# Mask and row sums of the first self-attention moved from TensorE to VectorE and ScalarE

## The edit

For this attention alone (`masked_late=True`) the mask product is left out, and each head's score product starts its own sum. VectorE does, for each head, one `tensor_tensor_reduce`: it adds mask and scores, negates the result into `expo`, and keeps the row's minimum in `negmax`. ScalarE does, for each head, one exponential with scale -1 and `negmax` as bias, which also sums each row into `sums`. The values lose their column of ones; the reciprocal is taken of `sums`. The signal `ones_set` is gone.

```diff
     def tensor(self, pe, t, u, k, before_mix=None):
...
-            nc.tensor.matmul(bank, g.ident_b[0:P, 0:P], self.mask[:].rearrange("p a b -> p (a b)"),
-                             start=True, stop=False, skip_group_check=True)
+            late = self.masked_late
+            if not late:
+                nc.tensor.matmul(bank, g.ident_b[0:P, 0:P], self.mask[:].rearrange("p a b -> p (a b)"),
+                                 start=True, stop=False, skip_group_check=True)
             for h in range(GH):
                 last = nc.tensor.matmul(bank[:, h * P:(h + 1) * P], self.query(u, self.head(k, h)),
-                                        self.key(t, u, self.head(k, h)), start=False, stop=(h == GH - 1),
+                                        self.key(t, u, self.head(k, h)), start=late, stop=(late or h == GH - 1),
                                         skip_group_check=True)
...
     def scalar(self, act, t, u, k):
...
-            nc.scalar.activation(part, part, ACT.Exp).then_inc(s["exps"], 1)
+            if self.masked_late:
+                for h in range(GH):
+                    last = nc.scalar.activation(part[:, h, :], part[:, h, :], ACT.Exp, scale=-1.0,
+                                                bias=self.negmax[:, k % 2, h:h + 1],
+                                                accum_out=self.sums[:, n % (LAG + 1), h:h + 1])
+                last.then_inc(s["exps"], 1)
...
     def vector(self, dve, t, u, k):
...
+            if self.masked_late:
+                wait_from(dve, s["turned_probs"], n - 1)
+                for h in range(GH):
+                    last = nc.vector.tensor_tensor_reduce(
+                        out=self.expo[:, k % 2, h, :], in0=bank[:, h, :], in1=self.mask[:, h, :], scale=-1.0,
+                        scalar=-NEG, op0=ALU.add, op1=ALU.min, accum_out=self.negmax[:, k % 2, h:h + 1])
+                last.then_inc(s["shifted"], 1)
+        if at and not self.masked_late:
             nc.vector.tensor_reduce(self.negmax[:, k % 2, :], bank, AX_X, ALU.max, negate=True)\
                 .then_inc(s["max_taken"], 1)
...
-            nc.vector.reciprocal(self.over_sum[:, kk % 2, :], bank[:, :, self.dv - 1]).then_inc(s["inverse"], 1)
+            wide = self.dv if self.masked_late else self.dv - 1
+            sums = self.sums[:, n % (LAG + 1), :] if self.masked_late else bank[:, :, wide]
+            nc.vector.reciprocal(self.over_sum[:, kk % 2, :], sums).then_inc(s["inverse"], 1)
...
 def wide_attention(nc, g, w, sb):
...
-    v = sb("a0_v", [P, 2, H, DH + 1])
+    v = sb("a0_v", [P, 2, H, DH])
...
-            nc, g, s, sb, "a0", H, DH + 1, g.mask_q,
+            nc, g, s, sb, "a0", H, DH, g.mask_q, masked_late=True,
...
-            nc.gpsimd.memset(v[:, :, :, DH:DH + 1], 1.0).then_inc(s["ones_set"], 1)
-            pool.wait_ge(s["ones_set"], 1)
             kernel.taps_of_states(pool)
```

More of the change, by code:

```diff
@@ L306, with __init__ @@
 class Attention:
-    def __init__(self, nc, g, s, sb, name, H, dv, mask, head, query, key, value, out):
-        self.nc, self.g, self.s = nc, g, s
+    def __init__(self, nc, g, s, sb, name, H, dv, mask, head, query, key, value, out, masked_late=False):
+        self.nc, self.g, self.s, self.masked_late = nc, g, s, masked_late
         self.groups, self.dv, self.mask = H // GH, dv, mask
@@ L316, in __init__ @@
         self.negmax, self.over_sum = sb(f"{name}_negmax", [P, 2, GH]), sb(f"{name}_over_sum", [P, 2, GH])
+        self.sums = sb(f"{name}_row_sums", [P, LAG + 1, GH])
     def before(self, t, u, k, lag):
@@ L371, in scalar @@
             part = self.expo[:, k % 2, :, :]
-            nc.scalar.activation(part, part, ACT.Exp).then_inc(s["exps"], 1)
+            if self.masked_late:
[4 more added lines that the diff above has]
+                last.then_inc(s["exps"], 1)
+            else:
+                nc.scalar.activation(part, part, ACT.Exp).then_inc(s["exps"], 1)
         at = self.before(t, u, k, LAG - 1)
@@ L400, in vector @@
             bank = g.ps[0:P, 4 + kk % 2, 0:GH * self.dv].rearrange("p (h d) -> p h d", h=GH)
-            nc.vector.reciprocal(self.over_sum[:, kk % 2, :], bank[:, :, self.dv - 1]).then_inc(s["inverse"], 1)
+            wide = self.dv if self.masked_late else self.dv - 1
+            sums = self.sums[:, n % (LAG + 1), :] if self.masked_late else bank[:, :, wide]
+            nc.vector.reciprocal(self.over_sum[:, kk % 2, :], sums).then_inc(s["inverse"], 1)
             dve.wait_ge(s["inverse"], n + 1)
-            nc.vector.tensor_tensor(self.out(tt, kk), bank[:, :, 0:self.dv - 1],
-                                    over(self.over_sum[:, kk % 2, :], self.dv - 1), ALU.mult)\
-                .then_inc(s["mixed_kept"], 1)
+            nc.vector.tensor_tensor(self.out(tt, kk), bank[:, :, 0:wide], over(self.over_sum[:, kk % 2, :], wide),
+                                    ALU.mult).then_inc(s["mixed_kept"], 1)
     def drain(self, slot, eng):
@@ L554, in wide_attention @@
     rows_of = lambda h: slice(DH * (h % 2), DH * (h % 2) + DH)
-    with stage(nc, "a0", "ones_set", "q", "k", "v", "q_kept", "k_kept", "v_kept", "on_turned", "onT_kept",
+    with stage(nc, "a0", "q", "k", "v", "q_kept", "k_kept", "v_kept", "on_turned", "onT_kept",
                "projected", "added", *ATTEND, *StateKernel.SIGNALS) as (block, s):
@@ L623, in tile @@
                 a.tensor(pe, t, u, 3, turn_before)
-            pe.wait_ge(s["ones_set"], 1)
             features(0, wq, "q")
@@ L682, in _ @@
             keep_queries(0, 0)
-            act.wait_ge(s["ones_set"], 1)
             keep_values(0, 0)
@@ L720, in tile @@
                 a.vector(dve, t, u, 3)
-            dve.wait_ge(s["ones_set"], 1)
             keep_keys(0, 0)
```

## The computation

```python
def _L0_attn_ref(x, Wq, Wk, Wv, Wo, bo):          # x: layer-normed, (32, 56, 128)
    q = split_heads(x @ Wq)                       # 16 heads of 64
    k = split_heads(x @ Wk)
    v = split_heads(x @ Wv)
    scores = jnp.einsum('bhid,bhjd->bhij', q * beta, k)
    mask_value = -jnp.finfo(scores.dtype).max
    causal = jnp.triu(jnp.ones((n, n), dtype=bool), k=1)
    scores = jnp.where(causal, mask_value, scores)
    attn = jax.nn.softmax(scores, axis=-1)
    out = jnp.einsum('bhij,bhjd->bhid', attn, v)
    ...
x = x + _L0_attn_ref(_layernorm(x, axis=-1), ...)
```

## The kernel as it stood

| | |
|---|---|
| time, median of 3 executions | 2645.18 us (2643.08 to 2750.37) |
| profiled execution, span of the slowest core | 2642.5 us |
| TensorE, VectorE, ScalarE, GpSimd busy | 2087.8, 1704.3, 994.6, 821.5 us |
| stretch 200 to 260 us (in the first self-attention): TensorE, VectorE, ScalarE busy | 60.00, 29.53, 20.52 us |
| the same stretch: granted TensorE clock | 1.00 |
| last output projection of this attention starts | 335.1 us |

### Profiler output for the unedited kernel

The page is one execution under the profiler, slowest core; times in us unless marked ns, Lnnn a source line. Parts: engine busy times, 40 slices in busy tenths (PEclk is TensorE's granted clock), DMA queues, the critical chain, the costliest instruction groups (busy, mean ns, idle before and its releaser), DMA issues. The chain is left out here.

```text
span 2642.5 us, 29826 instructions; the slowest of 8 cores (2598.5 to 2642.5 us)
## 1 busy us (share of the span) xinstructions
PE 2087.8 (79%) x10586; PEld 1573.5 (60%) x10586; DVE 1704.3 (64%) x2289; ACT 994.6 (38%) x1756; POOL 821.5 (31%) x734
## 2 busy tenths in 40 slices
PE   5999919999889997768889889889857645425777
PEld 4888819898777776755555555555525624415534
DVE  3555538877536665658988989989851359643661
ACT  2333312222167762335545545545512213112431
POOL 2370037766377763212222222222210103101210
PEclk9999955656689998869999999999976866566786
DMA  1000025433010000011111111111110020001200
GB/s 48 1 1 1 1 69 161 122 112 106 9 41 25 9 5 1 15 53 53 47 42 53 47 41 53 48 41 53 36 49 20 7 70 18 0 10 20 69 2 11
DMA packets 51285, 103.86 MB, mean 39 GB/s; under 512 B 13426, under 2 KB 32142, under 8 KB 51136
## 3 DMA queue, kind: packets, MB, share of 16 engines
q1 hardware_dynamic: 39482, 95.57, 12.2%
q10 hardware_dynamic: 11658, 6.39, 1.0%
HBM read 101.81 MB, written 0.14 MB: 39 GB/s over the span
## 5 line engine op out<-in xcount | busy, mean ns | idle before, releaser
L1862 PE MATMUL ps<-x_sc,x_tok 125*97 125x448 f32 x864 | 398.8, 595 | 0.0
L2029 DVE TENSOR_REDUCE x_top<-x_sc 125x448 f32<-125x1792 f32 x108 | 353.7, 3300 | 18.6 <-ACT x_sc L1977 18.0
L1982 ACT ACTIVATE x_sc<-x_sc 125x896 f32<-125x896 f32 x216 | 205.6, 952 | 357.6 <-DVE x_sc L2049 353.9
L2049 DVE TENSOR_TENSOR x_sc<-x_sc,ps 125x896 f32<-125x896 f32 x216 | 218.7, 1081 | 85.3 <-PE ps L1849 85.3
L1862 PEld LDWEIGHTS ps<-x_sc,x_tok 125*97 125x97 f32 x864 | 150.3, 183 | 150.0 <-issue 144.7
L1977 ACT COPY x_sc<-ps 125x448 f32<-125x448 f32 x432 | 212.3, 535 | 61.7 <-PE ps L1836 51.1
L1834 PE MATMUL ps<-x_q_high,x_k_high 96*125 96x448 f32 x432 | 182.0, 421 | 8.6 <-DVE x_q_low L2024 2.5
L1359 POOL TENSOR_TENSOR f_h_low<-f_h,f_h_high 128x448 fp32r<-128x448 f32 x128 | 155.2, 1225 | 60.0 <-ACT f_h_high L1391 58.0
L1932 POOL TENSOR_TENSOR x_diag<-ident,x_negmax 112x448 fp32r<-112x448 f32 x36 | 33.6, 932 | 425.6 <-DVE x_negmax L2041 425.6
L209 POOL TENSOR_SCALAR stat<-stat 112x4 f32<-112x4 f32 (+1 forms) x42 | 8.0, 191 | 500.4 <-DVE stat L194 415.1
L1836 PE MATMUL ps<-x_q_high,x_k_low 96*125 96x448 f32 x432 | 163.3, 378 | 0.0
(11 more groups left out here) (499 smaller groups left out, 4757.1 us busy)
## 6 DMA issues: line engine op xcount, KB each, us to landing
x_kT<-in_ctxT SPq DMA_DIRECT2D x68, 562.5 KB, 8.7
x_tok<-in_ctx SPq DMA_DIRECT2D x36, 568.4 KB
x_raw<-in_ctx SPq DMA_DIRECT2D x32, 568.4 KB
f_w<-in_L_ffn_ew SPq DMA_DIRECT2D x12, 256.0 KB
f_raw<-in_L_ffn_WfcT SPq DMA_DIRECT2D x10, 256.0 KB
f_raw<-in_L_ffn_WprojT SPq DMA_DIRECT2D x10, 256.0 KB
x_top_tok<-in_ctx SPq DMA_DIRECT2D x4, 568.4 KB
x_top_kT<-in_ctxT SPq DMA_DIRECT2D x4, 562.5 KB
```

The costliest lines, as they stand in the source:

```text
L1862: last = nc.tensor.matmul(g.ps[0:DC + 1, 3 + 2 * (n % 2), 0:R], tok[:, n % CONTEXTS, c, :], sc[:, n % 2, c, :], start=(c == 0), stop=(c == ...
L1982: nc.scalar.activation(part, part, ACT.Exp).then_inc(s["probs"], 1)
L2029: nc.vector.tensor_reduce(top[:, j, :], sc[:, n % 2, j * CP:(j + 1) * CP, :].rearrange("p c r -> p r c"), AX_X, ALU.max).then_inc(s["part_ ...
L2049: nc.vector.tensor_tensor(part, part, under(g.ps[0:LP, 4, 0:R], CE), ALU.add).then_inc(s["shifted"], 1)
```

## Forecast, written ahead of the run

TensorE was taken to set the pace in the first self-attention. Per tile 2.4 - 4 x 0.29 = +1.25 us, over 16 tiles +20 us, and a few for the bias operand, gave 2668 us, about 0.9% slower; range 2632 to 2698.

## On the chip

New time over old: 1.0153, so slower.

The changed kernel took 2685.51 us (median of 4 executions, 2680.02 to 2691.25). Of the executions of the kernel before beside it, some were disturbed, which lifts their plain median to 2694.78 us; every ratio in this document, unlike the plain medians, leaves disturbed executions out. By it the changed kernel takes 1.0153 times as long as the one before, 95% interval 1.013 to 1.0176. That is 40 us slower.

A forecast was written before the change was run, and what follows sets the result against it.

The forecast's parts named there:

- What paces the stage: First self-attention: TensorE busy for all of 200 to 260 us at full clock; ScalarE's added 1.4 us a group free on average.
- The step that failed: the clock: Output projection: its later start counted as about 1.7 us a tile, with TensorE taken at full clock.
- The gain of the mask products: TensorE, 64 groups of the first self-attention: 0.29 us saved a group, 18.6 us if nothing else came in its way.
- The wait: Before each output projection: ScalarE's and VectorE's longer work delays it by 1.4 + 0.4 + 0.3 - 0.37 = 1.7 us.
- A second chain: From the add after the projection through exponential and copies to the next mix: 1.5 us of room, perhaps 0.7 us more.
- The way to the other side: ScalarE's small exponentials and reads overlap or are shorter than priced, TensorE stays gapless, all 18 us come home: 2627 us.

## Review

### Why the prediction named the wait and missed the clock

The main cause of the outcome, 1.0153 times the time before (40 us), is a wait of 0.9 to 1.3 us of TensorE before each output projection and, more than that, the half clock that this idle time brings to it: 1.70 us a tile on average, against 0.33 us for the wait less what the missing mask products save. The wait comes from ScalarE: its four exponentials with accumulator reads stand ahead of the copies that the projection needs. With ScalarE's copies moved ahead of the exponentials, and nothing else altered, the kernel took 2643.18 us, 0.9968 times the time before (interval 0.9916 to 1.0019).

- **What paces the stage.** The forecast said that TensorE does, gapless at full clock, and that ScalarE's average load does not matter while its place before the projection does. That held: the changed kernel's TensorE waits for ScalarE's copies in every tile, and ScalarE's part alone, put into the kernel before, makes a wait of 0.61 us in every tile and a time 1.0121 times as long (1.0057 to 1.0184).
- **The step that failed: the clock.** The forecast counted the projection's wait as lost time and nothing more; its sum priced every product at full clock. But after the wait the granted clock falls to its half level, 1.2 GHz, in 76 of 104 tiles (13 on each of eight cores), mostly for about 3.3 us (0.55 over 3.7 us), and the 16 product rows of the projection take 3.64 us instead of 2.00. That is 1.64 us in such a tile, about 8 us in seven of the 76, and it was no term of the sum. With unused products in the gap, so that the projection still started late but TensorE did not idle, the clock stayed at 1.00 from 100 to 310 us and the ratio fell from 1.0153 to 1.0056. The Trainium skill, in the page "TensorE: Matmul & The Clock Gate", section "A second HAM failure mode: psum-queue depth-cycling", tells of TensorE that idles briefly between groups of products often enough for its clock to swing between half and full rate; the trace agrees, with a wait of 1.02 us once in 20.2 us. The Trainium skill, in the same page's table under "Why this matters for your kernels", warns of idle gaps between bursts of products that are longer than these; here gaps of 1.0 to 1.3 us were enough, and the measurement decides.
- **The gain of the mask products.** Forecast 0.29 us a group, from the start of the mask product to the start of the score product behind it. Measured, with the copies moved ahead and TensorE gapless: a tile takes 17.46 us against 18.22 before, so 0.76 us for four groups, 0.19 us a group. Behind the key products the score products start after 1.92 us (289.67 to 291.59) where they took 2.11 us before (282.90 to 285.01). The mask product started 1.83 us behind the key products (284.73), sooner than the score products do without it: it overlapped the end of the work ahead, so the distance between two starts was more than it cost.
- **The wait.** Forecast 1.7 us: 1.4 for ScalarE's longer exponentials, 0.7 for VectorE's fused steps, less the 0.37 by which the copies were early before. Measured 1.10 us: a tile of the changed kernel without the half clock takes 18.56 us (81.81 to 100.37), the gapless tile 17.46. From the first exponential to the copy behind it ScalarE takes 1.50 us (257.57 to 259.07) where it took 0.48 (273.43 to 273.91), 1.02 more. The exponential starts 2.67 us behind the score products (254.90 to 257.57), against 2.45 (270.98 to 273.43), so VectorE's part is 0.22 us. The projection could start 0.19 us sooner without the mask product. Less the 0.37 of room these come to 1.06, close to the 1.10. With ScalarE's part alone a tile took 18.90 us, 0.68 more than before; with ScalarE's part taken back and the rest left in, the wait was at most 0.35 us, in three tiles of each core. ScalarE's group takes 1.50 us and not 1.95, since the 187 ns read of the accumulator overlaps the exponential: the 376 ns exponentials start every 375 ns, reads included. VectorE's fused operations start every 0.195 us and a group is through in 0.87 us, less than the 1.1 us forecast.
- **A second chain**, from the add after the projection to the next product with the values, was given 0.7 us. It cost nothing: those products start right behind the turning products (288.93 and 288.49 in the changed kernel), with no wait, 0.8 us after the copy that they need is done (288.17).
- **The way to the other side** was named as a gapless TensorE and 2627 us. The kernel becomes gapless once ScalarE's order is mended, but takes 2643 us: 0.19 us a group instead of 0.29, and more half clock in the stage's tail (25.1 us on average from the thirteenth tile to the last projection, against 21.5 before).

So direction and mechanism of the wait stood; the wait and the second chain were priced too high and the gain of the mask products too high; and the clock was missing. Without the clock the forecast's own terms come to 0.33 us a tile, some 5 us in all, where it had 1.25 us a tile and 20 us. That it came as near as +23 us to the measured +40 us is luck: its overpriced terms stood in for part of the missing one.

What stays open: why the half clock lasts 16 to 20 us in some places, and why the same wait is followed by it in some tiles and not in others (45 of 104 with a wait of 0.61 us, 76 of 104 with 0.9 to 1.3 us). At the start of the stage the changed kernel's TensorE idles twice, for 0.39 and 0.29 us, on cores 0 and 1 alike; on core 1 the clock is then 0.50 from 57 to 76 us, and on core 0 it stays at 1.00. No run was made for this.

### What to carry to other kernels

In a stage that TensorE paces without a gap, an idle microsecond is not priced by its length: look at the granted clock of the stretch behind it, and count the products that would run at half speed. Before work is moved to an engine with much idle time, look at what that engine must deliver right behind it and how much room TensorE has there; putting the urgent copy ahead of the longer work took 1.8% off this kernel by itself. And the price of a small product taken out is the change of the tile's period, which can be less than the distance between two starts.

### What the runs showed of the hardware

- A wait of TensorE of 0.9 to 1.3 us once per tile of 20 us was followed by the half clock in 76 of 104 tiles, mostly for about 3.3 us and in seven of them for 16 us and more, on all eight cores (mean granted clock over 100 to 310 us between 0.89 and 0.93, against 1.00 on all eight before). With six unused products in that gap it was 1.00. A wait of 0.61 us was followed by it in 45 of 104 tiles.
- An accumulator read of ScalarE is listed with 187 ns, but it overlaps the exponentials: a 112x112 exponential with bias is listed with 376 ns, and with its read it costs 375 ns from start to start. Four of them cost 1.50 us where one of 112x448 takes 0.58.
- VectorE's fused add and minimum of 112x112 from PSUM with a bfloat16 mask lasts 0.27 us and starts every 0.195 us, its accumulator read of 83 ns included. Four take 0.87 us, where a maximum and an add of 112x448 took 1.25:

```profile
289.23 0.28 DVE L404 CUSTOM_DVE_ANT_0 a_expo<-ps,mask_q 112x112 f32<-112x112 f32 x1 [2.56 <-PE ps L350]
289.43 0.08 DVE L404 DVE_READ_ACCUMULATOR2_ANT a_negmax<- 112x1 f32 x1
289.43 0.27 DVE L404 CUSTOM_DVE_ANT_0 a_expo<-ps,mask_q 112x112 f32<-112x112 f32 x1
289.63 0.08 DVE L404 DVE_READ_ACCUMULATOR2_ANT a_negmax<- 112x1 f32 x1
289.63 0.27 DVE L404 CUSTOM_DVE_ANT_0 a_expo<-ps,mask_q 112x112 f32<-112x112 f32 x1
```
